# Writing out the loops over batches in a four-stage transformer kernel

## The edit

`run_steps` no longer opens a loop: it writes every step out, with the step's number a constant. Order, buffers, operations and waits stay as they are; what was computed from a register (addresses, values of waits) is now fixed in the program. All engines' programs in all four stages go through `run_steps`. Two loops on the DMA-issuing engine don't, and stay: the loads of x in the first stage and the stores of the result in the last.

```diff
 def run_steps(engine, step, first, loop_from, loop_to, last):
 
-    for s in range(first, loop_from):
-        step(s, s % 2)
-    with engine.Fori(0, (loop_to - loop_from) // 2) as pair:
-        for k in range(2):
-            step(2 * pair + (loop_from + k), (loop_from + k) % 2)
-    for s in range(loop_to, last):
+    for s in range(first, last):
         step(s, s % 2)
```

## The computation

```python
x = x + _layernorm(_L0_attn_ref(_layernorm(x), ...))   # gated attention: relu(q k / pos)^2, causal, times a gate
x = x + _layernorm(_L0_ffn_ref(_layernorm(x), ...))    # channel mix: sigmoid(x_r W_r) * (relu(x_k W_k)^2 W_v)
x = x + _layernorm(_L1_attn_ref(_layernorm(x), ...))   # causal softmax attention, 16 heads of 8, rotary
x = x + _layernorm(_L1_ffn_ref(_layernorm(x), ...))    # soft mixture: dispatch and combine softmax, 512 slots, gelu
```

## The kernel as it stood

| what | before |
|---|---|
| median of 3 runs | 1447.64 us |
| profiled execution: time, span | 1445.99 us, 1444.3 us |
| TensorE matmul (PE) | 1293.5 us busy, 90% of the span |
| TensorE weight load (PEld) | 783.9 us, 54% |
| VectorE (DVE) | 1119.0 us, 77% |
| ScalarE (ACT) | 833.6 us, 58% |
| GpSimd (POOL) | 643.3 us, 45% |
| "issue" in the chain that ended last | 6.4% |
| instruction queues q8 and q14 | 77 packets, 1.26 MB; 40 packets, 0.32 MB |

### Profiler output for the unedited kernel

How to read it: one execution, slowest core, us unless ns; L and a number is a source line. 1 busy time by engine, 2 the same in 40 slices (tenths; PEclk the granted TensorE clock), 3 DMA queues, 4 the chain that set the end, 5 groups by cost and what they waited for, 6 DMA issues and landing times.

```text
span 1444.3 us, 32885 instructions
## 1 busy us (share of the span) xinstructions
PE 1293.5 (90%) x10596; PEld 783.9 (54%) x10596; DVE 1119.0 (77%) x3149; ACT 833.6 (58%) x1540; POOL 643.3 (45%) x954
## 2 busy tenths in 40 slices
PE   4998998697579999899999899997799999999997
PEld 2666665475334555444444445443476766667665
DVE  5899997476588999898989889973667777777763
ACT  3344444375337888787878788875344445344442
POOL 2455544375525666555656566544222222223211
PEclk9999999799759999999999999998799999999999
DMA  6000000000333333333333323300000000000000
GB/s 196 15 0 0 0 0 1 2 1 8 95 104 104 107 110 105 100 102 105 104 105 102 107 87 115 112 3 2 0 8 8 15 7 7 15 7 15 8 16 15
DMA packets 61273, 72.71 MB, mean 50 GB/s; under 512 B 5541, under 2 KB 50021, under 8 KB 61157
## 3 DMA queue, kind: packets, MB, share of 16 engines
q1 hardware_dynamic: 61156, 71.13, 16.9%
HBM read 32.77 MB, written 29.36 MB: 43 GB/s over the span
## 4 chain that ended last, share of the span: by engine, by line
PE 57%; DVE 6%; issue 6%; ACT 5%; POOL 4%; DMA 2%; SPq 1%; ACTq 0%; POOLq 0%; DVEq 0%
PE ps L1252 9%; PE ps L1198 6%; PE ps L1736 4%; PE ps L1784 4%; PE ps L1774 4%; PE ps L1762 4%; PE ps L1672 3%; ACT att_e L1112 3%; PE ps L1212 3%; PE ps L1685 2%; PE ps L1325 2%; PE ps L1283 2%; PE ps L1665 2%; PE ps L699 1%; PE ps L1678 1%
## 5 line engine op out<-in xcount | busy, mean ns | idle before, releaser
L1112 ACT ACTIVATE att_e<-ps 128x512 f32<-128x512 f32 x640 | 349.1, 602 | 72.6 <-PE ps L1198 67.8
L1071 POOL TENSOR_SCALAR_AFFINE_SELECT att_e<-att_e 128x512 f32<-128x512 f32 (+1 forms) x320 | 174.9, 547 | 230.9 <-ACT att_e L1112 226.2
L1198 PE MATMUL ps<-att_stacks 50*128 50x384 bf16 (+3 forms) x1024 | 216.2, 308 | 29.4 <-issue 11.8
L1212 PE MATMUL ps<-att_stacks 48*128 48x384 bf16 (+3 forms) x1024 | 213.6, 314 | 21.5 <-DMA att_stacks<-att_laid_out 13.3
L1252 PE MATMUL ps<-att_e,att_v 128*32 128x256 f32 (+2 forms) x2560 | 210.2, 402 | 8.0 <-POOL att_e L1071 5.8
L940 DVE TENSOR_REDUCE att_top<-ps 128x2 f32<-128x1024 f32 x128 | 155.4, 1216 | 43.2 <-PE ps L1232 42.9
L1198 PEld LDWEIGHTS ps<-att_stacks 50*128 50x128 bf16 x1024 | 69.2, 95 | 177.9 <-ACT att_e L1112 99.6
L942 DVE TENSOR_REDUCE att_top<-ps 128x2 f32<-128x768 f32 x128 | 121.7, 950 | 10.6 <-PE ps L1232 7.0
L1446 DVE TENSOR_REDUCE moe_top<-ps 128x1 f32<-128x512 f32 x128 | 84.5, 681 | 13.0 <-PE ps L1665 12.8
L1232 PEld LDWEIGHTS ps<-att_future_bf 64*128 64x128 bf16 x1280 | 75.7, 99 | 26.9 <-issue 6.6
L1212 PEld LDWEIGHTS ps<-att_stacks 48*128 48x128 bf16 x1024 | 70.1, 95 | 28.8 <-issue 17.0
(11 more groups left out here) (197 smaller groups left out, 2924.9 us busy)
## 6 DMA issues: line engine op xcount, KB each, us to landing
att_stacks<-att_laid_out SPq DMA_DIRECT2D x128, 192.0 KB
att_laid_out<-att_prep SPq DMA_DIRECT2D x32, 384.0 KB, 2.9
att_prep<-att_prep SPq DMA_DIRECT2D x64, 128.0 KB, 2.4
att_laid_out<-att_prep SPq DMA_DIRECT2D x32, 256.0 KB, 3.0
x<-in_x SPq DMA_DIRECT2D x16, 256.0 KB, 3.0
att_laid_out<-att_prep SPq DMA_DIRECT2D x32, 128.0 KB, 2.8
out<-x SPq DMA_DIRECT2D x16, 256.0 KB, 2.3
att_stacks<-att_top_row SPq DMA_DIRECT2D x64, 8.0 KB
```

What stands on the lines that cost most here:

```text
L1071: nc.gpsimd.affine_select(blocks, blocks, pattern, ALU.is_ge, 0.0, 0, -1).then_inc(causal_ok, 1)
L1112: nc.scalar.activation(e[:, j, i * N:i * N + N], ps[:, BK_SCORE + i, :], ACT.Exp, scale=DH ** -0.5).then_inc(exp_ok, 1)
L1198: last = nc.tensor.matmul(ps[:, BK_SCORE + i, c:c + N - tile * P], k_stack[rows, u, pair, tile * P:tile * P + P], q_stack[rows, u, pair, t ...
L1212: nc.tensor.matmul(top_bank(n, i)[:, c:c + (qt + 1) * P], q_stack[rows, u, head // 2, qt * P:qt * P + P], k_stack[rows, u, head // 2, 0:(q ...
```

## On the chip

Change in run time: -1.4%.

The kernel with every step written out took 1427.26 us (median of 4 runs, 1424.18 to 1428.28), the kernel before 1447.48 us beside it: a ratio of 0.9863, 95% interval 0.9835 to 0.989, a gain of 20.2 us. Run later on another occasion it took 1423.05 us against 1445.23 us (0.985, 0.9808 to 0.9892).

What follows compares the result with a forecast made beforehand. TensorE, busy nine tenths of the span, sets the pace; only its standstills at loop ends can be given back. 1447.6 - 22.0 (attention) - 1.2 (mixture) = 1424.4 us; predicted 1424 us, between 1417 and 1433.

Steps and rivals of the forecast that it cites:

- attention's loop at 22.0 us: Causal attention, steps 4 to 12: looped steps take 297.95 us against 275.9 us at the written-out pace, so the loop costs 22.0 us.
- four jumps of 5.5 us: Causal attention, steps 4 to 12: the loop's 22.0 us falls on four jumps back, 5.5 us each.
- other engines that jump at other moments: Causal attention: beyond TensorE's 3.03 us pause at the first jump, the rest is other engines handing their pause on.
- the strongest way to be wrong: Attention: reaching fresh code costs 5.5 us in each of ten steps, about 1481 us; slower by over 0.3% had chance 0.04.
- the fifth pair of steps: Causal attention's loop: the last pair leaves by falling through, without a jump back, and is not charged.
- the soft mixture 1.2 us: Mixture of experts, steps 2 to 10: 25.57 us a looped step against 25.42; eight steps at 0.15 us give 1.2 us.
- the gated stage and the channel mix nothing: Loops of the gated stage and the channel mix: no gain counted from writing them out.
- no new cost from the longer program: Whole kernel: no added cost expected, as written-out steps already kept the good pace when their code first came by.
- the 23.2 us forecast: Whole kernel: the forecast gain, made of 22.0 us in attention's loop and 1.2 us in the mixture of experts.

## Review

### Why the prediction was right

The main cause: TensorE's program in causal attention loops over a body of 1855 instructions, and each of its four jumps back has the code fetched again: nine packets of 16 KB a jump, while TensorE stands still for about 3 us and after most jumps then runs at half clock for some microseconds more. With this loop alone written out the kernel took 1430.19 us, 0.9891 of the kernel before; with it alone put back, 1441.77 us, 0.9973.

- The prediction priced attention's loop at 22.0 us, by comparing looped steps with copies of the same step that are already written out. That was right in place and nearly in size: over those eight steps the kernel went from 297.95 to 277.82 us, 20.1 us less (in other traces of the same loop written out they took up to 281.6 us). This was the step that carried the forecast.
- It split that into four jumps of 5.5 us, of which 3.03 us is TensorE's pause and the rest other engines that jump at other moments. The sum holds; the explanation of the rest fell. With all other engines' loops still in place, and TensorE's alone written out, the eight steps took 280.70 us; with the others written out and TensorE's put back, 298.44 us. So the rest, too, follows from TensorE's jump. Of the 21.6 us that the four steps with a jump are too long, 11.8 are pauses, 4.8 are TensorE's work taking longer, with its granted clock at 0.50 for about 3 us after three of the four jumps, and 5.0 are other waits in these steps, of which the runs do not show how much is late transfers.
- It took the pause to belong to the jump, and named as the strongest way to be wrong that it belongs to fresh code. Half right: the pause belongs to code that has to be fetched, but only after a jump. In the straight program TensorE goes through all its code for the first time, 85 packets of it, and most steps keep about 34.5 us. In the soft mixture, jumps over 649 and 1295 instructions cost nothing, and one over 1941 cost 7.0 us.
- It did not charge the fifth pair of steps, which leaves the loop by falling through: right. There are four pauses, and a body of four steps run twice has one.
- It gave the soft mixture 1.2 us: 1.05 us measured over the same eight steps. They belonged to VectorE's loop: with that alone written out, 204.52 us became 203.38.
- It gave the gated stage and the channel mix nothing: it was a little. Ten steps of the gated stage, by GpSimd's addition, went from 147.94 us (53.88 to 201.82) to 147.66 us (54.89 to 202.55). The channel mix, from its first such addition to its last, took 98.6 us in all five traces with its loops and 94.7 to 97.6 us in the eight without them (97.6 in the profile of the kernel after). Which engine's loop this was is not shown.
- It expected no new cost from the longer program: too good, by some microseconds. The written-out attention still has steps that are 0.5 to 2.5 us too long (one of 4.1 us in a second trace of the same kernel), where a packet of TensorE's program falls beside a transfer that has no slack. The profile after has 36.97 us from step 12 to step 13, where the trace before has 34.46. In the profiled runs this step and the eight before it fall 4.4 us short of what was forecast, and attention's step 1 comes 2.2 us earlier, which was not forecast; that is near the 3.0 us between the 23.2 us forecast and the 20.2 us measured, and the forecast came so close in part because the two go against each other.

### What to carry to other kernels

If some steps of a loop are also written out before or after it, the trace already holds the price of the loop: compare the distance of one instruction from step to step inside and outside. Here a loop with a short body was free on the engine that sets the pace (up to 1295 instructions), and one with a long body paid at every jump (from 1855); write out the long one first, or keep the body short, and count the instructions as they run. Then look at what still makes some steps longer than others: here a transfer without slack was worth another 9.8 us, by exchanging two independent products.

### What was not expected of the hardware

- The price of a jump is a step in the body's length: no pause at 649 and 1295 TensorE instructions, 2.6 to 3.4 us at 1855, 1.92 + 2.18 us at 1941, 2.65 us at 3697. More is fetched again than the body: nine 16 KB packets at 1855 and 1941 instructions, which are 7.2 and 7.6 of them, and 16 at 3697, which are 14.4.
- A pause of about 3 us did not always lower the clock. Of 17 such jumps in five traces two kept it at 1.00, after pauses of 2.68 and 2.69 us; after the others, 2.63 to 3.38 us, it fell to 0.50.
- A single 16 KB packet of TensorE's program was beside each 2.4 us transfer of the kernel after that took 2.8 to 3.2 us, though not every such packet delayed one.
- The other engines' programs were not fetched twice in the kernel before, so far as q14 shows: 40 packets of 8 KB, and the programs are about 39 times 128 instructions.
